# Output grouped by four nodes a partition, three of four classes finished during stride 4

### Which function is being tuned?

```python
h = relu(einsum('ts,bsh->bth', adj, x @ Wg0 + bg0))
h = relu(einsum('ts,bsh->bth', adj, h @ Wg1 + bg1))
for p in range(1, MAX_SKIP + 1):                     # MAX_SKIP = 4
    nw = Tv // p
    wins = h[:, :nw * p, :].reshape(Bv * nw, p, Hd)
    last = _lstm_last(Wih[p - 1], Whh[p - 1], bih[p - 1], bhh[p - 1], wins)
    idx = jnp.arange(nw) * p + (p - 1)
    h = h.at[:, idx, :].set(last.reshape(Bv, nw, Hd))
...
x = _layernorm(x + h, axis=-1)
```

### What does the change do?

`windows(s, 4, q)` gives every fourth node of a stream: class q, 128 nodes. Strides 1 to 3 alone write the classes 0, 1 and 2 in their last form; stride 4 overwrites only class 3. The output tile is now grouped so that a partition holds four neighbouring nodes. Classes 0 to 2 are transposed after the gates of stride 4's first step, into the bank of gate f, which that step does not use; the next step's gate f waits for the addition that reads it. Addition, statistics and scaling of the three classes follow the hidden states of the first, second and third step. Class 3 takes the same way after the last step. The residual no longer goes through a GpSimd copy into `X`: it is written to DRAM and read back in the new grouping. The output leaves in four DMAs instead of two.

```diff
-def by_clock(steps, units, halves):
+def by_clock(steps, units, halves, after=()):
...
         at += [(start + UNIT * u + SECOND * half, 1, s, f, (u, s)) for u in range(units) for half, f in halves]
+        at += [(start + UNIT * u + SECOND, 2, s, f, (s,)) for u, f in after]
...
-        u7 = [sb(f"u7_{s}", [P, SB * J, D]) for s in range(STREAMS)]
+        u7 = [sb(f"u7_{s}", [P, SKIP, D]) for s in range(STREAMS)]
+        Xq = [sb(f"Xq{s}", [P, SKIP, D]) for s in range(STREAMS)]
...
+            for b in range(OWN):
+                sp.wait_ge(dc["x6"], b + 1)
+                sp.dma_start(kept.rearrange("b (j p) d -> b p j d", p=P)[b], x6[b][:]).then_inc(s_kept[b // SB], 16)
+            by_fours = "(s b) (m q) d -> s (b m) q d"
             for s in range(STREAMS):
-                sp.wait_ge(e_["y"], s + 1)
-                sp.dma_start(out.rearrange("(q b) (j p) d -> q p (b j) d", b=SB, p=P)[s], u7[s][:])\
-                  .then_inc(st_out, 16)
-            sp.wait_ge(st_out, 16 * STREAMS)
+                sp.wait_ge(s_kept[s], 16 * SB)
+                sp.dma_start(Xq[s][:], kept.rearrange(by_fours, b=SB, q=SKIP)[s]).then_inc(s_near[s], 16)
+            for n_, part_ in enumerate([slice(0, LAST), slice(LAST, SKIP)]):
+                for s in range(STREAMS):
+                    sp.wait_ge(e_[s]["y"], n_ + 1)
+                    sp.dma_start(out.rearrange(by_fours, b=SB, q=SKIP)[s][:, part_, :], u7[s][:, part_, :])\
+                      .then_inc(st_out, 16)
+            sp.wait_ge(st_out, 16 * 2 * STREAMS)
...
-            def n6(b):
-                g.wait_ge(dc["x6"], b + 1)
-                g.tensor_copy(X[:, b, :, :], x6[b][:]).then_inc(gc["save"], 1)
-
-            by_clock({"zt": zt, "n5": n5, "g": gg, "n6": n6}, 0, [])
-
-            for s in range(STREAMS):
-                g.wait_ge(e_["st"], s + 1)
-                root(rsE[s][:], mvE[s][:, :, 1], veE[s][:], SB * J).then_inc(e_["rs"], 1)
+            by_clock({"zt": zt, "n5": n5, "g": gg}, 0, [])
+
+            for n_, part_ in enumerate([slice(0, LAST), slice(LAST, SKIP)]):
+                for s in range(STREAMS):
+                    g.wait_ge(e_[s]["st"], n_ + 1)
+                    root(rsE[s][:, part_], mvE[s][:, part_, 1], veE[s][:, part_], part_.stop - part_.start)\
+                        .then_inc(e_[s]["rs"], 1)
...
                     wait(pt, L_act[s]["g" if gate == "i" else gate], later_steps(u) if gate == "f" else u)
+                    if gate == "f" and (p, st) == (SKIP, 1):
+                        pt.wait_ge(e_[s]["u"], 1)
...
+                if (p, st) == (SKIP, 0):
+
+                    pt.wait_ge(L_act[s]["f"], later_steps(u))
+                    back(s, range(LAST))
+
+            def back(s, classes):
+
+                for q in classes:
+                    mm = pt.transpose(bank[4 * s + 1][:, q * P:(q + 1) * P], windows(s, SKIP, q), ident[:])
+                mm.then_inc(e_[s]["t"], 1)
...
-                for j in range(SB * J):
-                    mm = pt.transpose(bank[4 * s + 1][:, j * P:(j + 1) * P],
-                                      windows(s, 1, 0)[:, j * P:(j + 1) * P], ident[:])
-                mm.then_inc(e_["t"], 1)
+                back(s, range(LAST, SKIP))
...
+            def residual(s, classes, n_):
+
+                e_wait(s, "t", n_)
+                d.wait_ge(s_near[s], 16)
+                a, z = classes[0], classes[-1] + 1
+                d.tensor_tensor(u7[s][:, a:z, :], bank[4 * s + 1][:, a * P:z * P].rearrange("p (q d) -> p q d", d=D),
+                                Xq[s][:, a:z, :], ALU.add).then_inc(e_[s]["u"], 1)
+
+            def spread(s, classes, n_):
+
+                e_wait(s, "u", n_)
+                for q in classes:
+                    chain(d.bn_stats(bnE[s][:, q, :], u7[s][:, q, :]))
+                chain.sync()
+                for q in classes:
+                    e = d.bn_aggr(mvE[s][:, q, :], bnE[s][:, q, :])
+                    chain(e) if q < classes[-1] else e.then_inc(e_[s]["st"], 1)
+
+            def scaled(s, classes, n_):
+
+                e_wait(s, "rs", n_)
+                for q in classes:
+                    e = d.tensor_scalar(u7[s][:, q, :], u7[s][:, q, :], mvE[s][:, q, 0:1], rsE[s][:, q:q + 1],
+                                        ALU.subtract, ALU.mult)
+                    chain(e) if q < classes[-1] else e.then_inc(e_[s]["y"], 1)
...
-                     NU, [(0, cell), (1, hidden)])
-
+                     NU, [(0, cell), (1, hidden)],
+                     [(NU - 4, lambda s: residual(s, range(LAST), 1)), (NU - 3, lambda s: spread(s, range(LAST), 1)),
+                      (NU - 2, lambda s: scaled(s, range(LAST), 1))])
+
+            last = range(LAST, SKIP)
             for s in range(STREAMS):
...
+                residual(s, last, 2)
+                spread(s, last, 2)
             for s in range(STREAMS):
...
+                scaled(s, last, 2)
```

More of the change, by code:

```diff
@@ L40 @@
 SKIP = 4
+LAST = SKIP - 1
 GATES = 4
@@ L170, in bodies, with build @@
         steps[name](b, b % 2)
-def build(nc, t, out):
+def build(nc, t, kept, out):
     with ExitStack() as ctx:
@@ L228, in build @@
         rs = [sb(f"rs{k}", [P, J]) for k in range(NLN)]
-        bnE, mvE, veE, rsE = ([sb(f"{n}{s}", [P, SB * J] + k) for s in range(STREAMS)] for n, k in
+        bnE, mvE, veE, rsE = ([sb(f"{n}{s}", [P, SKIP] + k) for s in range(STREAMS)] for n, k in
                               [("bnE", [6]), ("mvE", [2]), ("veE", []), ("rsE", [])])
@@ L354, in build @@
         dc = sems("dc", ["st5", "y", "V", "max", "R", "st6", "x6", "U0", "U1"])
-        gc = sems("gc", ["rs5", "yb", "rs6", "save"])
+        gc = sems("gc", ["rs5", "yb", "rs6"])
         L_pe = [sem(f"Lpe{s}") for s in range(STREAMS)]
@@ L358, in build @@
         L_dve = [sems(f"Ldve{s}", ["c", "h"]) for s in range(2)]
-        e_ = sems("e", ["t", "st", "rs", "y"])
+        e_ = [sems(f"e{s}", ["t", "u", "st", "rs", "y"]) for s in range(STREAMS)]
         st_out, s_lstm = sem("st_out"), sem("s_lstm")
+        s_kept, s_near = [sem(f"s_kept{s}") for s in range(STREAMS)], [sem(f"s_near{s}") for s in range(STREAMS)]
         dchain, gchain = sem("dchain"), sem("gchain")
@@ L1449, in cell, with e_wait @@
                     d.tensor_tensor(c_, c_, ig[s][:, 0:n_], ALU.add).then_inc(L_dve[s]["c"], 1)
+            def e_wait(s, name, n_):
+                d.wait_ge(e_[s][name], n_)
+            def residual(s, classes, n_):
[18 more added lines that the diff above has]
+                    chain(e) if q < classes[-1] else e.then_inc(e_[s]["y"], 1)
             def hidden(u, s):
@@ L1503 @@
     out = nc.dram_tensor("out_x", (OWN, N, D), F32, kind="ExternalOutput").ap()
-    build(nc, t, out)
+    kept = nc.dram_tensor("kept_x", (OWN, N, D), F32).ap()
+    build(nc, t, kept, out)
     shared = {"in_" + n: a for n, a in host.items()}
```

### What does the profiler show before the change?

One profiled execution on the slowest core, in us unless ns is written; L12 is line 12 of the kernel. 1 busy time (PEld: TensorE's weight loads), 2 busy tenths in 40 slices (PEclk: granted clock), 3 DMA queues, 4 the chain that ended last, 5 costly groups with the idle time before them and its releaser, 6 DMA issues.

```text
span 629.8 us, 14023 instructions; the slowest of 8 cores (625.6 to 629.8 us)
## 1 busy us (share of the span) xinstructions
PE 566.6 (90%) x4438; PEld 450.9 (72%) x4438; DVE 414.9 (66%) x1694; ACT 435.4 (69%) x1195; POOL 230.6 (37%) x451
## 2 busy tenths in 40 slices
PE   4999799889999999999999999999864985989993
PEld 3899788767877777877878778777653433876883
DVE  5521534788889889889888888877853345743435
ACT  1443376979989889989989989989732933537552
POOL 1321433274464465355355446335442004020001
PEclk9999899999999999999999999999987896989987
DMA  8930000011011011011011011000000000000001
GB/s 252 322 101 0 2 2 2 3 35 35 2 36 35 2 35 34 3 35 36 2 35 35 2 35 36 2 2 2 2 1 1 0 1 1 1 0 1 1 2 33
DMA packets 14008, 18.28 MB, mean 29 GB/s; under 512 B 880, under 2 KB 10864, under 8 KB 13296
## 3 DMA queue, kind: packets, MB, share of 16 engines
q1 hardware_dynamic: 13936, 17.40, 9.1%
HBM read 16.87 MB, written 0.52 MB: 28 GB/s over the span
## 4 chain that ended last, share of the span: by engine, by line
PE 59%; DVE 8%; ACT 3%; issue 3%; POOL 2%; POOLq 0%; DVEq 0%; ACTq 0%
PE bank L907 7%; PE bank L1078 6%; PE bank L862 6%; PE bank L997 5%; PE bank L898 4%; PE bank L981 4%; PE bank L957 4%; PE bank L968 4%; PE bank L927 3%; PE bank L854 3%; PE bank L849 2%; PE bank L939 2%; PE bank L922 2%; PE bank L884 2%; PE bank L885 2%
## 5 line engine op out<-in xcount | busy, mean ns | idle before, releaser
L638 ACT ACTIVATE Ex<-bank,nmax 128x256 f32<-128x256 f32 x256 | 119.0, 478 | 43.2 <-DVE nmax L1279 43.2
L1279 DVE CUSTOM_DVE_ANT_0 bank<-bank,MaskBias 128x256 f32<-128x256 f32 x256 | 100.8, 450 | 21.2 <-PE bank L898 21.1
L494 POOL TENSOR_TENSOR ve<-mv,eps 128x2 f32<-128x2 f32 x104 | 22.6, 217 | 164.8 <-DVE mv L1233 163.6
L495 POOL TENSOR_TENSOR rs<-ve,nhalf 128x2 f32<-128x2 f32 x104 | 72.8, 700 | 8.1
L907 PE MATMUL bank<-ident,Ex 128*128 128x128 f32 x512 | 72.6, 275 | 1.6 <-ACT Ex L638 1.3
L651 ACT ACTIVATE PTs<-bank 128x512 f32<-128x512 f32 x128 | 66.6, 628 | 0.7 <-POOL Hall L482 0.7
L907 PEld LDWEIGHTS bank<-ident,Ex 128*128 128x128 f32 x512 | 58.5, 141 | 6.6 <-ACT Ex L638 5.2
L638 ACT ACTIVATION_READ_ACCUMULATOR Ex<-bank,nmax 128x1 f32 x256 | 53.6, 209 | 0.0
L1230 DVE BATCH_NORM_STATS2 bn<-bank 128x6 f32<-128x128 f32 x128 | 31.6, 288 | 18.8 <-PE bank L939 9.3
L482 POOL TENSOR_TENSOR Hall<-rows,Yt 128x512 f32<-128x512 f32 x16 | 20.8, 1302 | 58.6 <-ACT Yt L588 58.6
L862 PE MATMUL bank<-AhT,Xn 128*128 128x256 f32 x128 | 37.9, 420 | 4.2 <-POOL Xn L543 4.1
(11 more groups left out here) (239 smaller groups left out, 1395.1 us busy)
## 6 DMA issues: line engine op xcount, KB each, us to landing
Tring<-in_xT SPq DMA_DIRECT2D x16, 256.0 KB, 3.0
Xring<-in_x SPq DMA_DIRECT2D x16, 256.0 KB, 3.4
Hall<-in_xT SPq DMA_DIRECT2D x1, 2048.0 KB, 19.1
weights<-in_weights SPq DMA_DIRECT2D x1, 1152.0 KB, 10.6
Hall<-in_xT SPq DMA_DIRECT2D x1, 1024.0 KB, 12.9
Wih<-in_L_gnn_WihT SPq DMA_DIRECT2D x1, 1024.0 KB, 20.8
Whh<-in_L_gnn_WhhT SPq DMA_DIRECT2D x1, 1024.0 KB, 23.0
Hall<-in_xT SPq DMA_DIRECT2D x1, 768.0 KB, 8.2
```

Of the source, the lines that this page charges most:

```text
L495: return g.tensor_tensor(out_, tmp, nhalf[:, 0:n_], ALU.pow)
L638: e = a.activation(Ex[h][:, j, :], Hd[h][:, j * N:(j + 1) * N], ACT.Exp, scale=-1.0, bias=nmax[:, h, j:j + 1], accum_out=rsum[par][:, h, j ...
L1279: e = d.tensor_tensor_reduce(o, o, MaskBias[:, j, :], -1.0, LARGEST, ALU.add, ALU.min, nmax[:, h, j:j + 1])
```

### How long did it take before?

| what | value |
|---|---|
| median of the runs | 632.17 us |
| profiled execution, span of the slowest core | 629.8 us |
| TensorE busy / VectorE / ScalarE / GpSimd over the span | 90% / 66% / 69% / 37% |
| granted TensorE clock, 600 to 611 us | 0.84 |
| granted TensorE clock, 611 to 617 us | 1.00 |
| TensorE busy, 611 to 617 us | 6.00 of 6.00 us |
| TensorE busy, 617 us to the end | 2.86 of 13.00 us |
| idle of TensorE before the gates at 600.18 us | 0.77 us |
| store of the output, issue to landing, each of two | 2.3 us |

### Did it help?

Faster: a run takes 0.66% less time than it did.

The kernel after takes 627.31 us (median of four runs, 627.15 to 628.39). The ratio to the kernel before is 0.9934, with a 95% interval from 0.9915 to 0.9952: faster by 0.66%, which on 632.17 us is 4.2 us (3.0 to 5.4). The profiled execution's slowest core, now core 1, has a span of 625.1 us against 629.8.

The account below looks back on a forecast made before the run. The prediction took TensorE's gate matmuls to bound stride 4, followed by a serial tail of 9.0 us. From 632.2 us it took 3.3 for the tail and added 0.8 for transposes: 629.7 us, 628.4 to 631.3 in 8 of 10 cases.

Parts of the forecast that it names:

- The tail's computing shrinks by 3.3 us: Serial tail after the last hidden state: with one class of four left, scalings end near 623.7 us instead of 627.0.
- The store keeps its 2.8 us: End of the span, after the last scaling: the output store was to stay near 2.8 us.
- Six transposes cost TensorE's bound stretch 0.8 us: Stride 4 on TensorE: six transposes take about 1.0 us, stream 0's partly in an idle moment; 0.8 us charged.
- VectorE's early work fits into its idle time: Stride 4 on VectorE: 2.3 us extra a stream, in pieces of about 0.6, 1.1 and 0.8 us, each within idle time.
- The residual through DRAM and the dropped GpSimd copies cost nothing: Residual's way through memory ends long before it is wanted, and the copies GpSimd loses cost nothing: no time charged.
- The other side, 633.4 us by a stall at gate f: Stride 4's second step: TensorE stalls at gate f, statistics delay both states, some 4.5 us; slower by over 0.3%: 0.06.

### Why the prediction missed the size and had the direction

The change made the kernel 0.66% faster (4.2 us, 3.0 to 5.4), where 2.5 us were forecast. The median of 627.31 us lies 1.1 us below the forecast range (628.4 to 631.3), which the interval of the ratio, 626.8 to 629.1 on 632.17, overlaps. **The main cause is that three quarters of the output work (turning back, residual, norm, store) left the serial tail and ran in the waits of stride 4.** With the same kernel, grouping and residual included, but with all four classes at the end, the time was 631.51 us, ratio 0.9993 [0.9982, 1.0005]: no gain was left that the runs can tell. The stretch from the first gates of stride 4 that wait for stride 3's last state to the end of the span grew from 24.91 to 29.21 us (29.67 in the kernel before). The terms below are read from this stretch, as medians over eight cores; the timed ratios are too coarse for the store and the clock.

- **The tail's computing shrinks by 3.3 us: right.** From the last hidden state to VectorE's last scaling it went from 6.25 to 2.73 us, 3.52 less. Of the small excess, 0.15 us lies ahead of the last variance, which was there 1.39 us after the last hidden state where 1.54 was forecast; from there to the last scaling it took 1.34 us, forecast 1.4, although GpSimd's root with its addition, taken as 0.9 us, measured 0.55 and 0.19.
- **The store keeps its 2.8 us: wrong, by 0.85 us.** From the last scaling to the end it took 2.01 (2.86 before). With a single late store of 256 KB a stream in the changed kernel it was 2.52, so 0.5 us is the smaller last store and about 0.35 the regrouping; the kernel with all four classes at the end, regrouped too, had 2.47. The prediction did not look at what the change does to the DMA that ends the span.
- **Six transposes cost TensorE's bound stretch 0.8 us: wrong in sign, and the largest miss.** On the path stood only 0.34 us, stream 1's; stream 0's fell wholly into the idle moment, where a part was supposed. And the stretch up to the last hidden state fell by 0.37 us (20.56 to 20.19). The granted clock gave it, a term that the forecast did not have: before, it fell to 0.50, its 1.2 GHz level, some 1.4 us behind TensorE's idle moment of 0.77 us ahead of the gates at 600.18, and eight recurrent matmuls took 1.77 us there in place of 1.07. With stream 0's three transposes alone put into the kernel before, their results unread, the clock stayed at 1.00 on all eight cores and the stretch was 19.85 us, 0.71 less. With the early transposes taken out of the changed kernel, and the other engines' early work kept, it fell again on all eight and the stretch was 20.54 us. The 0.71 given back less the 0.34 of stream 1's transposes is the 0.37. Whether the shorter idle time or the added work kept the clock up stays open. The table of before showed that there was something to gain here: a clock of 0.84 from 600 to 611 us ahead of 1.00. The Trainium skill, "TensorE: Matmul & The Clock Gate", section "What's actually happening", says that "the default state is throttled, and activity releases the throttle". The traces agree: with three transposes more in the moment the full 2.4 GHz was kept, in either kernel.
- **VectorE's early work fits into its idle time: right.** Its idle before a cell's first product fell from 1.15 us to 0.21 and 0.38, still ended by ScalarE, and TensorE's turn from one recurrent batch to the next stayed at 2.71 us. The three pieces were given as 2.3 us a stream, though 0.6, 1.1 and 0.8 add up to 2.5; they measured 0.55, 0.99 and 0.85, 2.39 in all.
- **The residual through DRAM and the dropped GpSimd copies cost nothing: right, as far as the runs can tell.** The read back is issued at 555.7 and 556.8 us and lands 2.8 us later, some 40 us before the first addition needs it (601.13), and the slowest cores of the two profiles start their first gates at 567.45 and 567.44 us. The kernel with all four classes at the end keeps both and was no slower than before; its interval leaves room for a cost of at most about 0.8 us (an estimate: 0.3 us of its upper bound and the 0.46 us that its stretch had gained).
- **The other side, 633.4 us by a stall at gate f: did not come.** Stream 0's addition ended at 601.68 us, ahead of the next step's matmuls at 601.97, TensorE shows no idle time there, and the last hidden state came 0.37 us earlier, not later.

The sum with what was measured: 3.52 + 0.85 + 0.37 = 4.74, against the stretch's 4.76; the forecast had 3.3 + 0 - 0.8 = 2.5. All three terms missed to the same side, so none of the misses hid another.

### What carries over to other kernels?

Look for output that is already final while a serial recurrence still runs, and move its whole way out, to the store, into the waits of the engines that don't set the pace; here that took 4.3 us off a 29 us stretch (29.21 to 24.91) without delaying the recurrence. Before charging work that moves onto the bounding engine, read the granted clock on both sides of the place where it goes: filling an idle moment can give back more than the work costs, here 0.71 us for three transposes off the path. The last DMA is part of the tail too, so its bytes and its piece size are terms of the sum.

### What did the runs show of the hardware?

- An idle moment of 0.77 us of TensorE, amid matmuls of 128 columns, was followed by some 3 us at half the granted clock on all eight cores in three kernels (before, all four classes late, the changed kernel without early transposes); with 0.42 us idle there and three transposes in between, the fall came on no core of three kernels (after, before with the idle moment filled, after with one late store). Read in slices of 0.5 us, the fall came 1.1 to 1.4 us behind the end of the idle moment on all 24 cores (an estimate). Idle moments alone don't tell: in the kernel before, TensorE idled 0.92 us ahead of stride 2 and 1.01 us ahead of stride 3, amid matmuls of 256 and 170 columns, and the clock stayed at 1.00 on all eight cores. What sets these apart was not tried. Core 0 of the kernel before, timeline of TensorE:

```profile
573.49 3.44 PE L1078 MATMUL bank<-Hall,Wih 128*128 128x256 f32 x14 [0.92 <-DVE Hall L1457]
...
584.56 3.44 PE L1078 MATMUL bank<-Hall,Wih 128*128 128x170 f32 x14 [1.01 <-DVE Hall L1457]
```

- Half the clock did not slow all matmuls alike. In the kernel before, the fourteen input matmuls (with `Wih`) during which the clock fell took 3.45 us, against 3.42 with the clock kept up; the eight recurrent ones (with `Whh`) behind them took 1.77 us against 1.07, which is nearly all of the 0.71 us. At the full clock the fourteen took 3.44 us with 256 and with 170 columns too, so their width did not set their time.
- The same 256 KB a stream, to the same output, landed in 2.0 to 2.2 us when each partition held four neighbouring nodes (2 KB together in DRAM) and in 2.3 to 2.7 us when it held four separate rows of 512 bytes; 64 KB in rows of 512 bytes took 1.5 or 1.6 us, so a quarter of the bytes saved only some 0.5 us.
